# A bound on how far ahead of its consumer the GpSimd engine issues row gathers

## The edit

A constant `LEAD` = 24 and one more wait in POOL's loop. The gather of chunk c, from c = 25 on, is issued only when `alpha_ready` says that the alphas of c - 24 steps of this layer are done. Ring, slots, waits for a free slot and for landings stay as they are, and no other engine's instructions change.

```diff
 RING = 98
+LEAD = 24
 UN = 4
...
                     if c >= RING:
                         pool.wait_ge(S["u_ready"], l * STEPS + c - RING + SPAN + 1)
+                    if c > LEAD:
+                        pool.wait_ge(S["alpha_ready"], l * STEPS + c - LEAD)
                     if n >= GQ:
                         pool.wait_ge(got[n % GQ], 16 * (n // GQ))
                     nc.gpsimd.indirect_dma_start(
```

## The program it belongs to

```python
def conv(x, src, dst, qw, qb, kw, kb, vw, vb, sw, sb):      # H = 2 heads, D = 128
    q, k, v = ((x @ w + b).reshape(N, H, D) for w, b in ((qw, qb), (kw, kb), (vw, vb)))
    alpha = einsum('ehd,ehd->eh', q[dst], k[src]) / sqrt(D)
    m = segment_max(alpha, dst)
    ex = exp(alpha - m[dst])
    w = ex / (segment_sum(ex, dst)[dst] + 1e-16)
    agg = segment_sum(w[:, :, None] * v[src], dst)
    return agg.mean(axis=1) + x @ sw + sb

h   = conv(x, src, dst, q1.., k1.., v1.., s1..) + x @ lin1_w + lin1_b
out = conv(h, src, dst, q2.., k2.., v2.., s2..) + h @ lin2_w + lin2_b
return layernorm(x + out)
```

## Baseline

| | us |
|---|---|
| median of 3 runs | 1652.61 (1647.07 to 1652.87) |
| the profiled execution | 1656.37 |
| its span, first to last instruction | 1654.5 |
| PE busy | 1067.5 (65%) |
| DVE busy | 979.1 (59%) |
| ACT busy | 844.8 (51%) |
| POOL busy | 747.1 (45%) |

### Its profile

The page is one execution under the profiler, slowest core; times in us unless marked ns, Lnnn a source line. Parts: engine busy times, 40 slices in busy tenths (PEclk is TensorE's granted clock), DMA queues, the critical chain, the costliest instruction groups (busy, mean ns, idle before and its releaser), DMA issues.

```text
span 1654.5 us, 33672 instructions
## 1 busy us (share of the span) xinstructions
PE 1067.5 (65%) x6752; PEld 828.2 (50%) x6752; DVE 979.1 (59%) x5154; ACT 844.8 (51%) x2738; POOL 747.1 (45%) x801
## 2 busy tenths in 40 slices
PE   2003778777776777678870127776777676767886
PEld 2002456556555555566750015655555564656675
DVE  2003886766566565668940028765656565666897
ACT  1002665556564655568620016555555565656775
POOL 7770005565555655530037730355565655565000
PEclk7556797988888978999995558989899888888998
DMA  4210012222222222220022211122222222222001
GB/s 117 66 52 16 21 33 62 65 63 62 67 62 58 63 61 66 55 53 21 1 71 53 59 28 39 51 63 62 61 69 63 63 57 60 68 55 65 15 2 39
DMA packets 51520, 87.12 MB, mean 53 GB/s; under 512 B 16270, under 2 KB 24740, under 8 KB 51332
## 3 DMA queue, kind: packets, MB, share of 16 engines
q0 software_dynamic: 25024, 51.30, 12.1%
q10 hardware_dynamic: 17216, 27.80, 5.9%
q1 hardware_dynamic: 9091, 5.89, 1.2%
HBM read 81.58 MB, written 3.34 MB: 51 GB/s over the span
## 4 chain that ended last, share of the span: by engine, by line
PE 36%; issue 21%; DVE 15%; another core or an unknown queue 5%; ACT 4%; DMA 3%; POOL 3%; DVEq 2%; ACTq 0%; POOLq 0%; SPq 0%
PE ps L790 20%; PE ps L778 13%; DVE junk L1073 5%; DVE acc L1104 4%; POOL gathered L449 3%; ACT whot L588 2%; DMA gathered<-h_rows,src_e 2%; DMA gathered<-in_x,src_e 1%; PE ps L890 1%; DVEq L1073 1%; DVEq L1104 1%; PE ps L874 1%; DVE hot_t L1064 1%; DVE max_b L1144 1%
## 5 line engine op out<-in xcount | busy, mean ns | idle before, releaser
L790 PE MATMUL ps<-gathered,whot 128*128 x3328 | 612.9, 315 | 135.6 <-issue 65.6
L588 ACT ACTIVATE whot<-apart,below 128x128 f32<-128x128 bf16 x1664 | 562.9, 389 | 269.1 <-PE ps L790 220.5
L778 PE MATMUL ps<-table,hot_t 128*128 x2496 | 473.7, 303 | 272.5 <-issue 122.3
L790 PEld LDWEIGHTS ps<-gathered,whot 128*128 128x128 f32 x3328 | 490.6, 213 | 230.3 <-issue 189.4
L1073 DVE SCALAR_TENSOR_TENSOR junk<-ps,gathered 128x129 f32<-128x129 f32 x1664 | 413.7, 287 | 290.0 <-PE ps L778 115.7
L449 POOL DMA_INDIRECT gathered<-in_x,src_e x391 | 371.6, 950 | 350.5 <-PE ps L790 238.4
L449 POOL DMA_INDIRECT gathered<-h_rows,src_e x391 | 371.7, 951 | 304.0 <-PE ps L790 207.2
L778 PEld LDWEIGHTS ps<-table,hot_t 128*128 128x128 bf16 x2496 | 261.9, 105 | 379.5 <-issue 327.3
L1104 DVE TENSOR_TENSOR acc<-ps,acc 128x258 f32 x832 | 351.9, 423 | 150.3 <-PE ps L790 112.8
L572 ACT ACTIVATE apart<-col_b,ndl_e 128x128 bf16<-128x128 bf16 x742 | 286.9, 387 | 0.0
L1073 DVE DVE_READ_ACCUMULATOR junk<-ps,gathered 128x1 f32 x1664 | 136.5, 82 | 0.1
(11 more groups left out here) (188 smaller groups left out, 631.6 us busy)
## 6 DMA issues: line engine op xcount, KB each, us to landing
dl_bc<-local_dst_rows ACTq DMA_DIRECT2D x102, 256.0 KB
gathered<-in_x,src_e POOLq DMA_INDIRECT x391
gathered<-h_rows,src_e POOLq DMA_INDIRECT x391
h_rows<-table SPq DMA_DIRECT2D x6, 256.0 KB, 2.3
out<-x_rows SPq DMA_DIRECT2D x6, 256.0 KB
dl_bc<-local_dst_rows SPq DMA_DIRECT2D x2, 256.0 KB
table<-in_L_gnn_q_w ACTq DMA_DIRECT2D x2, 128.0 KB
table<-in_L_gnn_k_w ACTq DMA_DIRECT2D x2, 128.0 KB
```

The source lines that it names most:

```text
L588: last = nc.scalar.activation(whot[:, c % UN, h, :], apart[:, c % UN, :], ACT.Exp, scale=FAR, bias=below[:, j % 2, h, o:o + 1])
L778: last = nc.tensor.matmul(bank_t[n % NB][:, 0:CW], hot_t[:, n // BC % 2, t % BC, :], table[:, bass.ds(b, 1), part, :].rearrange("p o c -> ...
L790: last = nc.tensor.matmul(bank_u[n % NB][:, h * C1:(h + 1) * C1], whot[:, c % UN, h, :], gathered[:, bass.ds(slot, 1), :].rearrange("p o c ...
```

## A guess before measuring

The prediction took PE to be stalled at both layers' starts by POOL's unbroken run of gathers. Gains of 53 us in layer 0 and 55 in layer 1, 108 off 1656.4, gave 1548 us, range 1505 to 1612.

## Timing with the edit

Faster: a run takes 6.4% less time than it did.

The changed kernel takes 1550.43 us (median of 4 runs, 1540.87 to 1552.84) beside 1652.74 us for the kernel before on the same chip: a ratio of 0.9361, 95% interval 0.9331 to 0.9392. The profiled execution took 1550.55 us with a span of 1548.7; the spans differ by 105.8 us. The forecast was 1548. The diff adds three lines ahead of these rows, so L449 is now L452, L778 is L781, L790 is L793, L1073 is L1076, L690 is L693, L491 is L494.

What follows compares the result with a forecast made beforehand.

Steps and rivals of the forecast that it cites:

- The cause: Start of both layers: POOL's unbroken run of 98 gathers makes PE finish one matmul in 2.8 us.
- Layer 0, start: From set-up to the first `step_t` of layer 0: it comes at 73 us, 80 us earlier.
- Freed 12.4 us after the run's last gather: Layer 0's set-up: 25 gathers end at 36.3 us, and PE is freed 12.4 us later, at 48.7.
- The 33 matmuls to be made up: Layer 0's set-up: matmuls formerly finished during the stall now follow it at about 0.37 us each, 12 us.
- the sign of being right: Layer 0's start: the first `step_t` at 65 to 85 us would show the forecast right.
- The locked stretch: Chunks 36 to 97 of layer 0, and 68 gathers in layer 1, interlocked with the steps: 1.45 us a gather.
- The sum: Both layers: 53 us earlier in layer 0 and 55 in layer 1, 108 off 1656.4, giving 1548 us.
- The middle: From chunk 98 on in each layer: pace stays 1.617 us a gather, the new wait costing nothing but its issue.
- Rival 1: Chunks 36 to 97: paced gathers cost PE nothing and go at 1.254 us, 26 us more gained, 1522; chance 0.13.
- Rival 2: Chunks 36 to 97: the stall returns in 24 us rounds, 2.5 us a gather, about 1680 us; chance 0.11.
- Rival 3: Both layers' starts: gathers aren't the cause, PE wakes when it did with 35 gathers out, 1710 us; chance 0.06.
- Rival 4: Some 65 moved gathers a layer: issues lengthen beside busy DVE, 32 us lost, 1580 us; chance 0.08.

Runs made afterwards that it cites:

- the experiment without late gathers: Changed kernel with chunks 98 to 390 of each layer not gathered, POOL setting one column of the slot instead, same waits: 1262.33 us.
- POOL's clearing: Kernel before, with layer 1's first 98 gathers replaced by POOL setting 600 columns of a scratch tile 98 times without a rest: 1521.25 us.

## Review

### Why the prediction was right, step by step

**The cause.** Right, and now shown from both sides: pauses without the wait (0.9347), the wait without pauses (0.9361), POOL's work without gathers (no stall). Its means as I read them were wrong in one point: by the records PE doesn't finish a matmul late, its signal comes late.

**Layer 0, start: 73 predicted, 51.67 measured.** Three terms were too large. Freed 12.4 us after the run's last gather: 41.95 - 36.41 = 5.5. The 33 matmuls to be made up, 12 us: they had been done, and their signals came within 43.10 - 41.95 = 1.15. From the first `xT` to the first `step_t`, 12.5: 51.67 - 43.10 = 8.6. Together 21.5 us, the whole miss, and outside the 65 to 85 us that I had named as the sign of being right. A shorter run leaves less behind it: the signals are free 5.5 and 5.9 us after the last gather of runs of 25 and 29 (41.95 and, in layer 1, 828.2), and 16.1 us after layer 1's 98 (986.2), though in all of them the gathers' last packet ends 2.2 us after the start of the last issue.

**The locked stretch: 1.45 us a gather predicted, 1.63 and 1.59 measured**, (188.61 - 85.91) / 63 for chunks 35 to 98 in layer 0, (938.73 - 830.46) / 68 for 30 to 98 in layer 1. I had taken the middle between 1.254 and 1.617; the upper end was right, and slightly passed. That the stretch lacks second halves gained nothing: I take it that there the price is set by gathers and PE's signals, not by PE's work; no run took the two apart in this stretch. That costs 63 x 0.18 = 11 us in layer 0 and 68 x 0.14 = 10 in layer 1.

**The sum.** Layer 0 gained 61.5 (53 predicted), layer 1 44.8 (55). Freed 41 us after the first gather, not 47, layer 1 began well, and lost it to the locked stretch and to a middle at (1416.86 - 938.73) / 292 = 1.637, not 1.617. So 108 was met with 106.3 by luck, since errors cancelled: the starts were put too dear, by 22 us in layer 0 and 4 in layer 1, the locked stretches too cheap by 21 and the two middles by 9. Either kind of error alone would have left the time inside the range from 1505 to 1612: 1548 - 26 = 1522, or 1548 + 30 = 1578.

**The middle** kept its pace, as said, with a lead of 16 or 17 and the new wait idle.

**Rival 1** (paced gathers cost PE nothing) falls with the experiment without late gathers: 1.15 against 1.61. **Rival 2** (rounds) is there in a mild form, POOL's runs of 5 or 6 gathers followed by waits of 2 to 3 us in the locked stretch; its 2.28 us a gather, the point from which it decides, wasn't reached, but LEAD 8 shows how near a tight bound comes to losing all. **Rival 3** (not the gathers) falls with POOL's clearing. **Rival 4** (longer issues beside DVE) falls with the medians of 944 ns, 946 and 947 in the earlier trace rows: they did not lengthen but for single ones, to 1229 and 1937. The prediction took 1195 ns for the longest issue in a layer; the earlier trace rows has 1279 in layer 1, which would have made this rival's price 43 us and not 32. The lock that the Trainium skill (DMA: Bandwidth & Descriptors, SWDGE vs HWDGE vs iDMA) describes between DVE's two-port modes and POOL's descriptors shows in no median here; whether DVE's instructions beside these gathers run in such a mode, no run shows.

**Open.** By which path POOL's issues hold up PE's signals, and whether other engines' signals are held up in a long run too, no run here shows; nor whether the recording of the trace has a part in it. Nor why pauses help in the first 98 gathers and not in the middle.

### What to carry to other kernels

Where POOL runs far ahead with indirect DMAs and another engine then looks asleep, pair each waiter with the instruction that it waits for by counting, not by the nearest row: a signal that comes tens of us late reads like a slow engine. Bound the run ahead, with enough slack that the bound is idle in the steady state (24 here; 8 bound everywhere and lost 77 us), and try a short pause between the issues of what may still run ahead (here 0.917 of the time before and not 0.936 with pauses behind the first 98 gathers, but 0.942 with pauses behind all). See where the bound or the pauses end: whatever the producer has fallen behind it then issues in one run, and the stall comes back there.

### What the hardware showed that I had not expected

- PE's signals, not its matmuls, are late: up to 86 us in the set-up and 40 us in layer 1 of the kernel before, passing at 1.31 to 1.40 us a PE instruction. With gathers 1.254 us apart a step costs 17 us, 1.47 apart 2.28, 1.85 apart 1.05, none 0.98 (each in one stretch of a layer's start).
- Freed, the signals come at once: the backlog of a run of 25 gathers was there 5.5 us after the last of them, and all of it within 1.15 us. Behind a run of 98 it took 16.1 us, 13 of them with POOL at rest and nothing moved.
- Row bytes play no part in the stall: 9 GB/s gives the stall of 55 GB/s.
- In the stall the granted clock is 0.50, the 1.2 GHz level, with PE's few matmuls at 0.82 us for a group of three that takes 0.53 outside it; the clock follows the stall: from 848 to 862 us it is still 1.00, and the `step_t` group that ended at 854.55 there is counted 2.6 us late already.
